# The norm of q moved from the queries to the shifted scores, with a new order of calls and PSUM banks

**Trace summary.** How to read it: one execution, slowest core, us unless ns; L and a number is a source line. 1 busy time by engine, 2 the same in 40 slices (tenths; PEclk the granted TensorE clock), 3 DMA queues, 4 the chain that set the end, 5 groups by cost and what they waited for, 6 DMA issues and landing times.

```text
span 519.6 us, 16421 instructions; the slowest of 8 cores (515.0 to 519.6 us)
## 1 busy us (share of the span) xinstructions
PE 457.4 (88%) x6478; PEld 382.9 (74%) x6502; DVE 415.0 (80%) x859; ACT 393.9 (76%) x753; POOL 368.2 (71%) x239
## 2 busy tenths in 40 slices
PE   3454799999999999999999999999999999999864
PEld 3243687788887878877888877887888788777754
DVE  2668789989989988999998899889898878764323
ACT  2433667988987988897898888889889878967643
POOL 4777868987788787788778789778876877751000
PEclk9997889999999999999999999999999999999865
DMA  5805200002130002200002200002100000000000
GB/s 173 196 24 145 53 1 23 23 3 57 49 93 3 23 21 85 74 25 0 23 23 82 64 23 23 2 26 81 44 1 3 3 2 3 3 0 3 2 1 21
DMA packets 7563, 19.53 MB, mean 38 GB/s; under 512 B 960, under 2 KB 2368, under 8 KB 6720
## 3 DMA queue, kind: packets, MB, share of 16 engines
q1 hardware_dynamic: 7488, 18.48, 12.3%
HBM read 18.21 MB, written 0.26 MB: 36 GB/s over the span
## 4 chain that ended last, share of the span: by engine, by line
PE 68%; DVE 11%; issue 10%; ACT 5%; POOL 4%; DMA 1%; SPq 0%; POOLq 0%; ACTq 0%; DVEq 0%
PE ring L1060 35%; PE pj L1060 14%; PE sc L1060 10%; PE ring L1093 4%; PE ring L1144 4%; ACT kT L521 3%; DVE t L308 2%; PE ring L1154 1%; DMA wst<-wqk_dram 1%; DVE norm_p L754 1%; DVE norm_a L752 1%; POOL t L445 1%; POOL t L425 1%; DVE xs_lo L931 1%; DVE norm_v L797 1%
## 5 line engine op out<-in xcount | busy, mean ns | idle before, releaser
L425 POOL TENSOR_TENSOR t<-t 128x1024 f32<-128x1024 f32 x48 | 113.7, 2368 | 25.1 <-DVE t L783 24.3
L445 POOL TENSOR_TENSOR t<-t,norm_r 128x1024 f32<-128x1024 f32 x48 | 91.4, 1906 | 41.3 <-DVE norm_r L763 41.3
L507 ACT ACTIVATE sq<-pj 128x512 f32<-128x512 f32 x96 | 58.2, 606 | 64.3 <-PE pj L1060 64.2
L783 DVE TENSOR_TENSOR t<-pj,rot 128x512 f32<-128x512 f32 x96 | 65.6, 684 | 17.6 <-ACT sq L507 16.3
L1060 PE MATMUL pj<-w_hi,xs_hi 128*128 128x512 f32 x96 | 46.8, 487 | 24.2 <-DVE xs_lo L931 15.5
L308 POOL TENSOR_TENSOR t<-raw,rot 128x512 f32<-128x512 f32 x48 | 61.5, 1280 | 2.4 <-ACT raw L516 2.4
L455 POOL TENSOR_TENSOR pn<-e,den 128x1024 f32<-128x1024 f32 x24 | 45.7, 1906 | 17.3 <-DVE den L850 17.3
L521 ACT ACTIVATE mixed<-ring 128x512 f32<-128x512 f32 x96 | 52.7, 613 | 3.2 <-PE ring L1060 3.2
L797 DVE TENSOR_REDUCE norm_v<-sq 128x32 f32<-128x2048 f32 x24 | 54.6, 2277 | 0.4 <-ACT sq L507 0.4
L1060 PE MATMUL ring<-mixed,wvo_sb 128*64 128x128 f32 x768 | 54.5, 285 | 0.0
L1093 PE MATMUL ring<-eye,t 128*128 128x128 f32 x384 | 54.2, 279 | 0.0
(11 more groups left out here) (125 smaller groups left out, 1138.2 us busy)
## 6 DMA issues: line engine op xcount, KB each, us to landing
wst<-wqk_dram SPq DMA_DIRECT2D x24, 256.0 KB, 3.4
wvo_sb<-wvo_dram SPq DMA_DIRECT2D x6, 1024.0 KB, 5.9
wf_sb<-wf_dram SPq DMA_DIRECT2D x6, 537.5 KB, 4.7
qsc_sb<-qsc_dram SPq DMA_DIRECT2D x6, 128.0 KB, 4.9
tab_sb<-tabs_dram SPq DMA_DIRECT2D x1, 512.0 KB, 6.7
mask_sb<-masks_dram SPq DMA_DIRECT2D x1, 384.0 KB, 3.5
aw_sb<-aw_dram SPq DMA_DIRECT2D x1, 256.5 KB, 4.9
x_sb<-x_dram SPq DMA_DIRECT2D x1, 256.0 KB, 2.9
```

The lines of the kernel that those rows point to most:

```text
L425: nc.gpsimd.tensor_tensor(v, v, t2[:, g, :], ALU.add).then_inc(joined.sem, 1)
L445: nc.gpsimd.tensor_tensor(v, v, norm_r[:, g * H:g * H + H].unsqueeze(2).to_broadcast([P, H, D]), ALU.mult).then_inc(normed.sem, 1)
L507: nc.scalar.activation(sq[:, c // 2, h:h + 512], pj[c % 2][:], ACT.Square).then_inc(squared.sem, 1)
L783: last = nc.vector.tensor_tensor(t1[:, n % 2, g, h:h + 512].rearrange("p (h d) -> p h d", h=heads), bank[:].rearrange("p (h d) -> p h d", ...
```

**Starting point.**

- median of 3 runs: 522.36 us (521.69 to 570.0)
- the profiled execution: 521.69 us
- its span on the slowest core: 519.6 us
- spans of the 8 cores: 515.0 to 519.6 us
- granted TensorE clock, mean of each core: 0.960 to 0.983
- busy: TensorE: 457.4 us (88%)
- busy: VectorE: 415.0 us (80%)
- busy: ScalarE: 393.9 us (76%)
- busy: GpSimd: 368.2 us (71%)
- chain that ended last: TensorE, VectorE, issue, ScalarE, GpSimd: 68%, 11%, 10%, 5%, 4%

**Computes.**

```python
def attn_layer(x, Wqkv, qs, ksc, Wo):
    q, k, v = split(x @ Wqkv)                # 16 heads of 64 each
    q = l2norm(q) * qs
    k = l2norm(k) * ksc
    q = q * cos * scale + rotate_half(q) * sin * scale
    k = k * cos / scale + rotate_half(k) * sin / scale
    sim = einsum('bhwie,bhwje->bhwij', q, look_back(k)) * 8.0
    attn = softmax(where(mask, -max, sim))
    return (attn @ look_back(v)) @ Wo

def ffn_layer(x, g, bln, W1, b1, W2, b2):
    a, gate = split((layernorm(x) * g + bln) @ W1 + b1)
    return a * gelu(gate) @ W2 + b2

xn = layernorm(x)
s = causal_attention(xn)                      # one head of 128
for i in range(6):
    y = attn_layer(shift_tokens(y), ...) + y  # y starts as xn
    y = ffn_layer(shift_tokens(y), ...) + y
return x + s * silu(y)
```

**Modification.** q is no longer multiplied by its 1/norm. Its transposes start from the join of the rotary parts (`joined`). The scores of un-normalised q are masked and shifted by their own row maximum in PSUM as before; then VectorE multiplies them by the positive 1/norm of q per head (`scale`), from PSUM into e in SBUF, and ScalarE takes the exponential of e in place. GpSimd multiplies only k. The 1/norms have three buffers in place of one, the score banks are released by `scale` and not by the exponential, a_y shares memory with a weight buffer, and the calls of all engines and the banks of the ring are in a new order, with the second half of `values`, `attend` and `ffn_out` a slot later.

```diff
-DRAIN = 7
-SLOTS = range(-3, STEPS + DRAIN)
+NORMS = 3
+DRAIN = 8
+SLOTS = range(-5, STEPS + DRAIN)
...
-BANK = {"Q": (0, 2,),
-        "K": (3, 0,),
-        "PT": (0, 2,),
-        "MIX": (2, 3, 0, 2,),
+BANK = {"Q": (3, 0,),
+        "K": (1, 0,),
+        "PT": (3, 1,),
+        "MIX": (1, 0, 2, 3,),
...
# GpSimd
-            def normalise(n, g):
+            def normalise(n):
...
-                pool.wait_ge(joined.sem, joined.of(n, g + 1))
-                v = t1[:, n % 2, g, :].rearrange("p (h d) -> p h d", h=H)
-                nc.gpsimd.tensor_tensor(v, v, norm_r[:, g * H:g * H + H].unsqueeze(2).to_broadcast([P, H, D]),
+                pool.wait_ge(joined.sem, joined.of(n, 2))
+                v = t1[:, n % 2, 1, :].rearrange("p (h d) -> p h d", h=H)
+                nc.gpsimd.tensor_tensor(v, v, norm_r[:, n % NORMS, H:2 * H].unsqueeze(2).to_broadcast([P, H, D]),
                                         ALU.mult).then_inc(normed.sem, 1)
...
             for s in SLOTS:
-                turn(s + 2, 0)
-                next_weights_low(s + 2)
-                join(s + 2, 0)
-                turn(s + 2, 1)
-                join(s + 2, 1)
                 next_rotary(s + 5)
-                normalise(s + 2, 0)
-                probabilities(s + 1)
-                normalise(s + 2, 1)
-                deviations(s)
+                join(s + 4, 0)
+                turn(s + 4, 1)
+                join(s + 4, 1)
+                normalise(s + 4)
+                probabilities(s + 3)
+                next_weights_low(s + 4)
+                deviations(s + 2)
+                turn(s + 5, 0)
...
# ScalarE
-                act.wait_ge(shifted.sem, shifted.of(n, 2))
-                if n:
-                    act.wait_ge(probs_ready.sem, probs_ready.of(n - 1, 1))
-                nc.scalar.activation(e[:], sc[:].rearrange("p (h k) -> p h k", h=H), ACT.Exp).then_inc(exp_made.sem, 1)
+                act.wait_ge(scaled.sem, scaled.of(n, 1))
+                nc.scalar.activation(e[:], e[:], ACT.Exp).then_inc(exp_made.sem, 1)
...
# VectorE
+            def scale(n):
+
+                if not valid(n):
+                    return
+
+                dve.wait_ge(shifted.sem, shifted.of(n, 2))
+                dve.wait_ge(norms_made.sem, norms_made.of(n, CHAIN))
+                if n:
+                    dve.wait_ge(probs_ready.sem, probs_ready.of(n - 1, 1))
+                nc.vector.tensor_tensor(e[:].rearrange("p (s c) k -> p s c k", s=2), sc[:].rearrange("p (s c k) -> p s c k", s=2, c=PAIRS),
+                                        norm_r[:, n % NORMS, 0:H].rearrange("p (c s) -> p s c", s=2).unsqueeze(3)
+                                        .to_broadcast([P, 2, PAIRS, 2 * W]), ALU.mult).then_inc(scaled.sem, 1)
...
             for s in SLOTS:
+                norms(s + 1, 5)
+                norms(s + 1, 6)
+                causal_bias(s + 2)
+                norms(s + 1, 7)
+                norms(s + 1, 8)
+                sums(s)
+                reciprocals(s)
+                causal_reciprocal(s + 2)
+                residual(s - 1)
+                rope(s + 2, 0)
+                causal_normalise(s + 2)
+                centre(s - 1)
+                rows_low(s)
+                rope(s + 2, 1)
+                variances(s - 1)
+                causal_add(s - 4)
+                probabilities_low(s, 0)
+                probabilities_low(s, 1)
+                standardise(s - 1)
+                rope(s + 2, 2)
+                affine(s - 1)
+                rope(s + 2, 3)
+                maxima(s + 1)
+                sums_of_squares(s + 2)
+                gated_values(s - 1, 0)
+                gated_values(s - 1, 1)
+                gated_values(s - 1, 2)
+                norms(s + 2, 0)
+                scale(s + 1)
+                layer_output(s - 1)
+                norms(s + 2, 1)
+                norms(s + 2, 2)
+                causal_max(s + 3)
+                norms(s + 2, 3)
+                norms(s + 2, 4)
+                input_low(s + 3)
...
# TensorE
-                pe.wait_ge(normed.sem, normed.of(n, g + 1))
+                if g:
+                    pe.wait_ge(normed.sem, normed.of(n, 1))
+                else:
+                    pe.wait_ge(joined.sem, joined.of(n, 1))
...
-                    pe.wait_ge(exp_made.sem, exp_made.of(n - 1, 1))
+                    pe.wait_ge(scaled.sem, scaled.of(n - 1, 1))
...
             for s in SLOTS:
+                values(s - 5, 1)
+                ffn_out(s - 6)
+                causal_scores(s - 2)
+                attend(s - 5, 0)
+                transpose_qk(s - 3, 0, 0)
+                attend(s - 5, 1)
+                causal_transpose(s - 3)
+                project(s - 2, 0)
+                project(s - 2, 1)
+                causal_project(s - 1)
+                transpose_qk(s - 3, 0, 1)
+                transpose_rows(s - 4)
+                causal_out(s - 5)
+                transpose_qk(s - 3, 1, 0)
+                mean(s - 5)
+                transpose_qk(s - 3, 1, 1)
+                project(s - 2, 2)
+                transpose_p(s - 4, 0)
                 variance(s - 5)
+                transpose_p(s - 4, 1)
+                scores_open(s - 3)
+                causal_mix(s - 3)
                 project(s - 2, 3)
...
```

More of the change, by code:

```diff
@@ L76 @@
 BANKS = 4
-BANK = {"Q": (0, 2,),
-        "K": (3, 0,),
-        "PT": (0, 2,),
-        "MIX": (2, 3, 0, 2,),
+BANK = {"Q": (3, 0,),
+        "K": (1, 0,),
+        "PT": (3, 1,),
+        "MIX": (1, 0, 2, 3,),
         "GATE": (1,),
-        "VALUE": (3,),
+        "VALUE": (2,),
         "OUT": (3,),
[L84 to L87, removed]
+        "U": (3, 0,),
+        "ROWS": (2,),
+        "A_QKV": (3,),
+        "A_SCORES": (2,),
         "A_PT": (2,),
-        "A_MIX": (0,),
-        "A_OUT": (1,),
+        "A_MIX": (2,),
+        "A_OUT": (0,),
         "MEAN": (3,),
-        "VAR": (1,),
-        "SPREAD": (1,),
-        "ATTN": (3,)}
+        "VAR": (2,),
+        "SPREAD": (3,),
+        "ATTN": (1,)}
 JOBS = []
 for s in SLOTS:
-    JOBS += [("VAR", s - 5, 0),
-             ("K", s - 3, 0),
+    JOBS += [("U", s - 5, 1),
+             ("OUT", s - 6, 0),
+             ("A_SCORES", s - 2, 0),
+             ("ATTN", s - 5, 0),
+             ("Q", s - 3, 0),
+             ("A_PT", s - 3, 0),
+             ("A_QKV", s - 1, 0),
+             ("Q", s - 3, 1),
+             ("ROWS", s - 4, 0),
+             ("A_OUT", s - 5, 0),
+             ("K", s - 3, 0),
+             ("MEAN", s - 5, 0),
+             ("K", s - 3, 1),
+             ("PT", s - 4, 0),
+             ("VAR", s - 5, 0),
+             ("PT", s - 4, 1),
+             ("A_MIX", s - 3, 0),
              ("SPREAD", s - 5, 0),
-             ("K", s - 3, 1),
              ("MIX", s - 4, 0),
              ("MIX", s - 4, 1),
-             ("GATE", s - 5, 0),
              ("MIX", s - 4, 2),
              ("MIX", s - 4, 3),
+             ("GATE", s - 5, 0),
              ("VALUE", s - 5, 0),
[L108 to L122, removed]
+             ("U", s - 4, 0)]
 JOBS = [job for job in JOBS if (causal if job[0].startswith("A_") else valid)(job[1])]
@@ L182, in build @@
         raw = sb("raw", [P, 2, 512])
-        norm_r, norm_v, norm_a, norm_p, norm_y, norm_z = (sb(f"norm_{k}", [P, 2 * H]) for k in "rvapyz")
+        norm_r = sb("norm_r", [P, NORMS, 2 * H])
+        norm_v, norm_a, norm_p, norm_y, norm_z = (sb(f"norm_{k}", [P, 2 * H]) for k in "vapyz")
         qT, kT = sb("qT", [P, PAIRS, P]), sb("kT", [P, PAIRS, W + T])
@@ L203, in build @@
         am, asum = sb("am", [P, NT, 2]), sb("asum", [P, NT, 2])
-        a_y = sb("a_y", [P, T])
-        a_gate = wst[:, 0]
+        a_gate, a_y = wst[:, 0], wst[:, 1]
         pj, sc = [ps(f"pj{n}", [P, 512]) for n in range(2)], ps("sc", [P, HD])
@@ L235, in build @@
         max_made, sum_made = signal("max_made", 1), signal("sum_made", 1)
+        scaled = signal("scaled", 1)
         shifted, rcp_ready, p_lo_ready = signal("shifted", 2), signal("rcp_ready", 1), signal("p_lo_ready", 2)
@@ L241, in build @@
         xs_hi_ready, xs_lo_ready = signal("xs_hi_ready", 1), signal("xs_lo_ready", 1)
-        turned, joined, normed, probs_ready = signal("turned", 2), signal("joined", 2), signal("normed", 2), signal("probs_ready", 1)
+        turned, joined, normed, probs_ready = signal("turned", 2), signal("joined", 2), signal("normed", 1), signal("probs_ready", 1)
         i_mean, i_var, i_spread = sem("i_mean"), sem("i_var"), sem("i_spread")
@@ L699, in _ @@
             for s in SLOTS:
[L700 to L731, removed]
+                centred_squares(s - 3)
+                keys(s - 1, 1)
+                probabilities_high(s - 2, 0)
+                probabilities_high(s - 2, 1)
+                square(s, 2)
+                square(s, 3)
+                copy_out(s, 1)
+                next_weights_high(s)
+                rows_in(s - 1)
+                causal_mixed(s - 1)
+                mixed_out(s - 2, 0)
```

(48 more changed lines are left out.)

**Effect.** The kernel now needs 3.9% more time.

| | before | after |
|---|---|---|
| median | 522.03 us | 541.21 us (540.72 to 544.0) |
| span of the slowest core | 519.6 us | 539.1 us |
| mean clock of that core | 0.964 | 0.945 |

The ratio after to before is 1.039, 95% interval 1.035 to 1.043: slower by 3.9%. Both medians are of four runs; one run before, of 570.0 us, was in the chip's slower state and is left out of the ratio.

A forecast was written before the change was run, and what follows sets the result against it. TensorE was taken to set the pace; about a third of its 17 us without a matmul plus 2 us of the last tile's path gave 8 us off 522.4, so 514 us, 504 to 527 in 8 of 10 cases.

The forecast's parts named there:

- about a third of the 17 us: Steady part, 80 to 480 us: the better order wins about a third of TensorE's 17 us without a matmul.
- the named ones: TensorE's idle pieces in one steady step of about 18.2 us: 0.69 us for rotary work, 0.61 us for an eviction.
- 2 us of the last tile's path: End of the kernel, from 480 us, with 13 us without a matmul: the change saves 2 us there.
- The estimate of 1.2 us: VectorE's added pass over 128x1024 from PSUM takes 1.2 us, as the 1.20 us reduction of the same scores.
- VectorE has room for it: VectorE, busy about 16.5 us of each 18.2 us step, would come to 17.7 with the added pass: just inside.
- little of this lies on the path: GpSimd loses a 1.91 us multiplication per step, 46 us in all; little of that was claimed to shorten the path.
- the strongest other way: In-order VectorE, 97% full, becomes the limit: 23 steps grow by 0.6 us, 536 us; slower by over 2% got 0.14.
- The short operation: VectorE's short operations that last long, as the 128x32 maximum of 1.28 us, may shorten with a less busy GpSimd.

**Why the prediction was wrong.**

The prediction said 514 us (504 to 527), 8 us faster, and 541.2 was measured.

**The main cause.** TensorE runs out of instructions: it stands for 21.5 us in the middle of scores and mixes, where no semaphore holds it, against 2.6 us before. The change moved GpSimd's weight split late in its list, and with it the loads that wait for it: the 1 MB loads of v/output weights start just ahead of the scores, where TensorE takes in about 150 instructions per us (64 weight loads and 64 products in 0.86 us). The packet with its next instructions then comes with the end of the load, and TensorE stands for up to 4.5 us in the middle of a call without a wait. Each of the seven stops of over 1.1 us ended 1.3 to 1.5 us after a packet of the instruction queue had landed. Behind the two longest stops of the steady part the clock was 0.74 and 0.56. With the same order, the same calls and the norm moved, but the loads held back by two waits until the scores or the attend products were done, the kernel took 516.8 us: 24 us less, and 0.8% *faster* than before. With the wait for the 1 MB loads alone it took 522.6. With the loads of layers 2 to 5 cut to their first 16 columns and the rest of these weights left out, the changed kernel took 525.5 us, and the kernel before, cut in the same way, 519.0. The reverse holds too: the kernel before, with four loads moved to its scores, took 528.1 us in place of 521.7. The Trainium skill (Runtime: NRT & Kernel Launch, Instruction fetch mechanics) says that the instruction store is refilled by a DMA queue of the engine in blocks of 16 KiB, and that this cost is "mostly hidden". The block size agrees with the 16.4 KB per packet here. In the kernel before, the cost was mostly hidden (2.6 us of such stops, nearly all of it one of 2.4 us); in the changed kernel, with 21.5 us, it was not. Why the packet comes so late within the DMA engines, no trace here shows: the Trainium skill (DMA: Bandwidth & Descriptors, Queues, rings and completion order) has each engine take turns between queues, packet by packet, and the packet of 296.2 us came with the last of the load. When that packet was asked for, no run shows, so the two can't be held against each other.

**The sum.** The step that failed is "about a third of the 17 us" of TensorE's idle time in the steady part. The 17 us were about right as the most that an order could win (the windows of the kernel before, from 80 to 480 us, sum to 18.2 us without a matmul). But the sum took for granted that a new order only takes idle pieces away. It did take the named ones away (the waits for rotary work and evictions, 6.2 and 6.6 us), and put 21.5 us of another kind in: where the new lists start the weight loads, and what that does to TensorE's instructions, had no term in the sum. Even with the loads put right by the two waits, the 20 steps from the fourth to the last reduction of squares (VectorE does one per step) took 371.7 us against 370.2 before: the third of 17 us wasn't there at all. Quiet steps, those without a stop, fell by 0.1 us only, from 18.15 to 18.05, and 5.3 us of stops were left in the scores where there had been 2.6. What the steps of the changed kernel show in place of a gain of some 6 us is a loss of 21.

**The end.** "2 us of the last tile's path" had the right sign and was too small. From the last reduction of squares to the end it took 65.7 us in place of 70.2, 4.5 less. With the loads held back it took 65.3, 4.9 less, and this is as much as the whole span gains there (514.7 us in place of 519.6).

**VectorE's pass.** The estimate of 1.2 us, from the reduction of the same scores, was right (1.21 us). That VectorE has room for it in the new order was right as well: the quiet steps are no longer than before. But "little of this lies on the path" was no property of the moved norm. With the norm alone moved, in the old order, the kernel took 541.9 us (521.0 before): each quiet step was 0.7 us longer, as the pass stood between the shift and the exponential, and the sum, the residual and the mean behind it, and the first step of a layer some 2 us, as VectorE was late with the input of the projection too. I had priced this as the strongest other way (0.6 us per step, 536 us), but for the wrong reason: I let it come from a full VectorE. VectorE was busy for 92% there; it was latency, in an in-order list. That the moved norm alone would cost this, I missed again before the experiment.

**The short operation.** The prediction hoped that a less busy GpSimd shortens VectorE's short operations, as the 128x32 maximum of 1.28 us. Its rows before, in the changed kernel and with the norm alone moved (count, then shortest, median and longest in ns):

```profile
L807 DVE TENSOR_SCALAR norm_v<-norm_v x24: 181/1278/1326, 25.9 to 451.7; 128x32 f32<-128x32 f32 x24
```

```profile
L806 DVE TENSOR_SCALAR norm_v<-norm_v x24: 164/168/2297, 28.6 to 477.4; 128x32 f32<-128x32 f32 x24
L806 DVE TENSOR_SCALAR norm_v<-norm_v x24: 238/1302/1319, 28.1 to 470.4; 128x32 f32<-128x32 f32 x24
```

It fell from a median of 1.28 to 0.17 us in the change, but with the norm alone moved it took 1.30 us, though GpSimd has as little work there. So it was not how busy GpSimd is, but what stands beside the operation. Before, all 24 maxima run beside GpSimd's work and end 0.03 to 0.06 us after one of its operations does. In the changed kernel this holds for 6 of them (0.74 to 2.30 us), and the 18 with no GpSimd operation beside them take 0.16 to 0.18 us. The nine short operations of the norms sum to 72.5 us before, 49.3 us in the changed kernel and 73.5 us with the norm alone moved.

**What to read next time.** The diff moved `next_weights_low` in GpSimd's list, and the queue's own waits before showed 246.6 us of waiting for that split and 37.5 us for the attend products. These two rows tell that loads of 1 MB would start elsewhere. The prediction looked at neither. Nor did it look at the one stop of 2.4 us on "issue" (idle time that ends on no semaphore) that the scores of the kernel before already had, at 64 us, with a 256 KB load (58.7 to 62.0 us) just ahead of it.

**What to carry to other kernels.**

When calls are reordered, follow the DMA issues too: find what each large load waits for, where it will start now, and what TensorE runs in the 6 us that it takes. In this kernel a 1 MB load belongs where TensorE has few, long instructions, and one more wait of the issuing engine can hold it there (24 us for two such waits here). Idle time that ends on "issue" within an unbroken series of products, at the same product on all cores, was here a late instruction fetch: look at the instruction queue in that window. Not all idle time on "issue" is one: where the program has a wait, look for its semaphore first. And a moved operation is to be priced in the chain that it enters, with its waits on both sides, not by how full its engine is.

**What the hardware showed beyond expectation.**

- An instruction fetch costs TensorE something even with no load in flight, where it falls into short products: 0.63 us at the scores with that packet alone on the DMA engines.
- The same 1 MB load did no visible harm behind the attend products, and up to 3.7 us at the scores of the steady part (4.5 us at the start). Of four loads at the scores of the changed kernel three made a stop, of four moved there in the kernel before two (2.63 and 1.38 us).
- In all four 1 MB loads of layers 2 to 5 of the changed kernel the only instruction packet within the load started 0.5 to 1.1 us before the load landed.
- A short VectorE operation on the norms takes 0.16 to 0.19 us alone, and with GpSimd operations beside it, it ends with one of them: the maximum took 1.28 us in the median before.
- A stop can be paid again in clock: 0.74 over the 6.5 us behind one of 3.67 us, 0.56 over the 7.2 us behind one of 3.15 us, 0.50 over the 5.7 us behind one of 2.25 us. Behind the stops of 1.18, 1.39 and 2.03 us of the changed kernel it stayed at 1.00.
